# Graph layer on one core: a third set of gathered edge messages kept on chip, in four borrowed places and the eight old ones

## The chip, the cores and the metric

The kernel runs on one NeuronCore of a Trainium2 chip. Its time is the time of one execution in device microseconds (us). Runs of one kernel are compared with runs of the other on the same chip. Besides the runs there is one profiled execution of the kernel before, with a trace of every instruction.

## The reference

A graph transformer layer over 3125 nodes of 256 features, in float32. `_L0_mix_ref` is four layers of linear attention and a feed-forward net (256 to 1024 to 256), `_L0_ffn_ref` a last block of attention over 64 slices. This case is about the third part:

```python
def _L0_gnn_ref(x, W, edge_row, edge_col, edge_val):
    support = jnp.matmul(x, W)
    msgs = support[edge_col] * edge_val[:, None]
    out = jax.ops.segment_sum(msgs, edge_row, num_segments=N_NODES)
    return out
...
xn = _layernorm(x, axis=-1)
x = x + _L0_gnn_ref(xn, L0_gnn_W, src, dst, edge_weight) + _L0_mix_ref(xn[None], ...)[0]
x = x + _L0_ffn_ref(_layernorm(x, axis=-1)[None], ...)[0]
```

There are 50,000 edges. The sum over the edges (`out`) is wanted only after the last of the four layers, so its work can be spread between the matmuls of the layers.

## The kernel before, in words

Nodes are 25 tiles of 125, in five groups of five. PE (the matmul engine), DVE (vector), ACT (scalar), POOL (GpSimd) and SP (which loads weights) each run one fixed list of steps, which `program()` writes out by hand; they meet through counting semaphores.

**The edges.** During layer 0 the edges are sorted by destination tile into chunks of 128 (`edge_records`), read back into `REC`, and `support` is stored in DRAM as `support_rows`. From then on there are NCH = 416 chunks, taken in 104 sets of HU = 4. For each set:

- POOL issues four indirect DMAs (line 866), each of which gathers 128 rows of `support_rows` of 1 KB into one place of `MSG`. `MSG` has UNIT = 8 places, so two sets. Before the first gather of a set, POOL waits until the set two before it has been multiplied (`agg_ready`, which a matmul of line 1093 raises).
- DVE makes the 128 x 125 matrices `HOT` (line 1598), which hold an edge's weight in the column of its destination. They too are two sets deep: those of set s + 2 are made between the additions of set s.
- PE does `edge_mm(s)`: four multiplications (line 1093), `HOT` by `MSG`, into PSUM. In front of them it waits for `hot_ready`, then for `msgs0` or `msgs1` (all four gathers of that set have landed), and for PSUM banks that DVE has emptied (`agg_done`). float32 makes two MATMUL records of one multiplication, so a set is 8 records.
- DVE does `edge_add(s)`: four additions of PSUM into `AGG` (line 1625), with the four `HOT` of line 1598 between them.

**Where the sets stand.** They are put into slots between the steps of the layers: 3 sets in the fourth group's part (a turn) of layer 1, 9 in the fifth's, 7 and then 12 in each turn of layer 2, 7 and then 10 in each of layer 3. In a turn the slots lie between pieces of the feed-forward net (`up`, line 1056, `down`, line 1066), of the attention (line 936, 962) and transposes (line 909). The two engines that make work for the slots are POOL and DVE; POOL has nothing else to do in that time.

**What else the change names.** `WG` holds the weights of `support` (layer 0 only), `IOTA` the numbers 0 to 415, of which the first 125 serve `HOT` and all serve only layer 0's lists; the last 256 columns of `big` are not used before the last block, which writes its slices there. `GS` and `MS` hold small matrices of the attention until layer 3 has used them. `LBI` and `SSUM` are buffers of the last block that lie over such tensors.

Of the kernel before, what the change touches and what calls it, by code (L numbers as in the profile page):

```python
# [13 lines left out]
D = 256  # L14
T = 125
NT = N // T
# [11 lines left out]
HU = 4  # L28
UNIT = 2 * HU
EC = -(-E // (128 * UNIT)) * UNIT  # L30
NCH = -(-(E + NT * 127) // (128 * UNIT)) * UNIT
RC = NCH + 2 * HU
SET = 14
assert EC % (2 * SET) == 0
FH, FD, FG = 8, 64, 64
INNER = FH * FD
# [432 lines left out]
def before(sem, *key):  # L469

    return START[key][sem]


def until(sem, *key):

    return END_[key][sem]


def wait(eng, sem, value):

    if value > 0:
        eng.wait_ge(sem, value)
# [10 lines left out]
def gps_layer(nc, x, src, dst, ew, w_gnn, w_qk, w_vo, w_1, w_2, cols, b_o, b_2, w_fx, w_xt, w_slice,  # L493
# [3 lines left out]
    sup_d = nc.dram_tensor("support_rows", (N, D), F32).ap()  # L497
# [3 lines left out]
    with ExitStack() as ctx:  # L501
        def sb(name, shape, dt=F32):
            return ctx.enter_context(nc.sbuf_tensor(name, shape, dt))
# [4 lines left out]
        big = sb("big", [128, NT * INNER])  # L508
# [9 lines left out]
        W1 = sb("W1", [128, KC, FF])  # L518
        W2 = sb("W2", [128, FB, D])
        UT = [sb(f"UT{h}", [128, FB, n * T]) for h, (_, n) in enumerate(HALF)]  # L520
        WQK = sb("WQK", [128, KC, 2 * D])
        WVO = sb("WVO", [128, KC, 2 * D])
        WG = sb("WG", [128, KC, D])
# [10 lines left out]
        GS = sb("GS", [128, KC, D])  # L534
        CM = sb("CM", [128, D])
        MS = sb("MS", [128, KC, D])
# [25 lines left out]
        MSG = sb("MSG", [128, UNIT, D])  # L562
        SUP = MSG[0:T, 0:G, :]
        HOT = sb("HOT", [128, 2, HU, T])
        IOTA = sb("IOTA", [128, 416])
# [41 lines left out]
        CC, TEMP, TI, BXC, BSL = gn_[:, 0:128], gn_[:, 128:136], gn_[:, 136:144], gn_[:, 144:148], gn_[0:T, 148:148 + FG]  # L607
        BOE = BO8
        WXS = WVO[:, :, :]
        LBI = WG[0:T, :, :].rearrange("p k n -> p (k n)")  # L610
        WVF = KT0[:, 0:4 * D].rearrange("p (j c) -> p j c", j=4)
        XHF = [XHA, XHC]
        XTF = [buf[:, 0:KC * GW].rearrange("p (k n) -> p k n", k=KC) for buf in (XTQ, QZ0)]
        SNEG = [QM[:, i * FH:(i + 1) * FH] for i in range(3)]
        SSD = [QMS[:, 1, i * FH:(i + 1) * FH] for i in range(3)]
        SSUM = GS[0:T, :, :].rearrange("p k n -> p (k n)")
        WFX, YT = W1[:, :, 0:INNER], W1[:, :, INNER:2 * INNER]
        M2 = W2[:, 0:4, :]
        TB, TS, UB = u0[:, 0:512], u0[:, 512:768], u0[:, 768:1280]
# [38 lines left out]
        def row_bank(k):  # L658
            return ROW[k % 2]
# [13 lines left out]
            "out_done",  # L673
            "e_bucketed", "e_short", "e_rank"})
        sem = {n: ctx.enter_context(nc.semaphore(n)) for n in names}
        sem.update({f"msgs{p}": ctx.enter_context(nc.semaphore(f"msgs{p}")) for p in range(2)})
        sent = [ctx.enter_context(nc.semaphore(f"sent{i}")) for i in range(2)]
        block = ctx.enter_context(nc.Block())

        def agg_bank(i):  # L680

            return ACC[i // 2][0:T, (i % 2) * D:(i % 2 + 1) * D]
# [95 lines left out]
        def _(pool):  # L778
# [66 lines left out]
            for e in range(EC):  # L845
                i = (e // SET) % 2
                if e % SET == 0 and e >= 2 * SET:
                    pool.wait_ge(sent[i], 16 * SET * (e // (2 * SET)))
                pool.indirect_dma_start(rec_d, bass.IndirectOffsetOnAxis(ap=REC0[:, e, 3:4].bitcast(I32), axis=0),  # L849
# [10 lines left out]
            pool.wait_ge(sem["sup_stored"], 16 * NG)  # L860

            for n in range(NCH):
                h = (n // HU) % 2
                if n % HU == 0 and n >= UNIT:
                    pool.wait_ge(sem["agg_ready"], n - HU)
                pool.indirect_dma_start(MSG[:, n % UNIT, :], None, sup_d,  # L866
                                        bass.IndirectOffsetOnAxis(ap=REC3[:, n, 0:1].bitcast(I32), axis=0)).then_inc(sem[f"msgs{h}"], 16)


# [9 lines left out]
            def ssum(t):  # L879
                pool.wait_ge(sem["s_ready"], until("s_ready", "soft", t))  # L880
                if t > 1:
                    pool.wait_ge(sem["s_summed"], t - 1)
                pool.tensor_tensor(SSUM, S[:, 0, :] if t == 1 else SSUM, S[:, t, :], ALU.add).then_inc(sem["s_summed"], 1)

# [4 lines left out]
        def _(pe):  # L889
# [194 lines left out]
            def edge_mm(s):  # L1084

                p = s % 2
                pe.wait_ge(sem["hot_ready"], HU * (s + 1))
                pe.wait_ge(sem[f"msgs{p}"], 16 * HU * (s // 2 + 1))
                pe.wait_ge(sem["ms_done"], before("ms_done", "edge_mm", s))
                for i in range(HU):  # L1090
                    if i % 2 == 0:
                        wait(pe, sem["agg_done"], HU * (s - 1) + i + 2)
                    pe.matmul(agg_bank(i), HOT[:, p, i, :], MSG[:, p * HU + i, :], start=True,  # L1093
                              stop=True).then_inc(sem["agg_ready"], 1)

            def offset():
# [65 lines left out]
            def norms():  # L1162
# [3 lines left out]
                pe.wait_ge(sem["t_done"], until("t_done", "norm_f", NG - 1, NP - 1))  # L1166
                pe.matmul(TURN[0][:, :], ones[0:T, :], SSUM, start=True, stop=False)
                pe.matmul(TURN[0][:, :], ones[0:T, :], S[:, NT - 1, :], start=False, stop=True).then_inc(sem["n_ready"], 1)
# [55 lines left out]
            def put(n):  # L1224
# [13 lines left out]
            layers({  # L1238
                "norm_a": norm_a, "norm_c": norm_c, "turn_q": turn_q, "support": support, "keys": keys, "queries": queries,
                "ctx": context, "gt": gt, "cm": cm, "mm": mm_, "attend": attend, "up": up, "part": part, "down": down, "edge_mm": edge_mm,  # L1240
                "offset": offset, "listed": listed, "fold": fold, "norm_f": norm_f, "logit": logit, "token": token, "norms": norms,
                "sturn": sturn, "project": project, "mix": mix, "ranks": ranks, "turned": turned_ranks, "paired": paired, "put": put})
# [164 lines left out]
        def _(dve):  # L1407
            steps = [0]

            def step(ins):  # L1410

                ins.then_inc(sem["dve_step"], 1)
                steps[0] += 1
                dve.wait_ge(sem["dve_step"], steps[0])
# [221 lines left out]
            def rank(r):  # L1636

                two = ((2 * r, HIT, SCAN, PART[0]), (2 * r + 1, HIT2, SCAN2, PART[1]))
                hits = [counted(dve.tensor_scalar(hit, BKT16, BT[:, b:b + 1], None, ALU.is_equal)) for b, hit, _, _ in two]
                scans, parts = [], []  # L1640
                for n, (_, hit, scan, _) in enumerate(two):
                    dve.wait_ge(sem["e_rank"], hits[n])
                    scans.append(counted(dve.tensor_tensor_scan(scan, hit, hit, 0.0, ALU.add, ALU.bypass)))
                for n, (b, hit, scan, part) in enumerate(two):
                    dve.wait_ge(sem["e_rank"], scans[n])
                    parts.append(counted(dve.scalar_tensor_tensor(PLACE if b == 0 else part, scan, OFF[:, b:b + 1], hit, ALU.add,
                                                                  ALU.mult)))
                for n, (b, _, _, part) in enumerate(two):
                    if b:
                        dve.wait_ge(sem["e_rank"], max(parts[n], ranked[0] if n else 0))  # L1650
                        counted(dve.tensor_tensor(PLACE, PLACE, part, ALU.add))
                dve.wait_ge(sem["e_rank"], ranked[0])
                if r == RANKS - 1:
                    dve.sem_inc(sem["e_ranked"], 1)
# [30 lines left out]
            def heads(a):  # L1685
                return a.rearrange("p (h s) -> p h s", h=FH)

            def over(a, parts):

                return a.unsqueeze(2).broadcast_to([parts, FH, FG])  # L1690
# [15 lines left out]
            def folded(i):  # L1706
# [8 lines left out]
                elif i == 3:  # L1715
                    step(dve.tensor_tensor(heads(LBI), heads(bank[0:T, :]), BSL.unsqueeze(1).broadcast_to([T, FH, FG]), ALU.add))
                    ins = dve.tensor_tensor(heads(LBI), heads(LBI), over(TI[0:T, :], T), ALU.mult)
                elif i == 4:
# [33 lines left out]
            def zadd(t):  # L1752
# [4 lines left out]
                dve.wait_ge(sem["row_ready"], r + 1)  # L1757
                dve.tensor_tensor(S[:, t, :], row_bank(r)[0:T, :], LBI, ALU.add).then_inc(sem["row_done"], 1)
                dve.wait_ge(sem["row_done"], r + 1)
# [121 lines left out]
```

## Time and profile before

| | us |
|---|---|
| runs, median of 3 (lowest to highest) | 1741.93 (1741.71 to 1747.82) |
| the profiled execution, as timed | 1745.19 |
| its span, first to last instruction | 1743.1 |
| PE busy | 1567.7 |
| DVE busy | 1036.8 |
| POOL busy | 863.1 |
| ACT busy | 608.2 |

The span is what the trace accounts for; 2.1 us of the profiled execution lie around it. PE is busy for 90% of the span. The edge sets run from 677 us to 1530 us of it, one every 8.2 us on the average, far less evenly than that.

### The profile page before, as it was taken

What the parts mean: (1) busy time and instruction counts of PE and PEld (TensorE: products, weight loads), DVE (VectorE), ACT (ScalarE), POOL (GpSimd) and SP (SyncE); (2) the same over time, 40 slices, a digit from 0 to 9 for tenths busy, and PEclk for the clock granted to TensorE, in tenths of its full rate; (3) what the DMA queues carried; (4) which work ended last, traced back from release to release, by engine and by line L of the source; (5) the groups of instructions that cost most, each with busy time, mean ns of one, the idle gap of its engine ahead of it and who ended that gap; (6) DMA issues with size and microseconds to landing.
All of it is one profiled execution on the core that took longest, in us unless ns stands there. A gap on an engine that the chain in (4) does not pass through costs nothing.

```text
span 1743.1 us, 21842 instructions
## 1 busy us (share of the span) xinstructions
PE 1567.7 (90%) x6849; PEld 1207.3 (69%) x6849; DVE 1036.8 (59%) x2974; ACT 608.2 (35%) x1523; POOL 863.1 (50%) x892
## 2 busy tenths in 40 slices
PE   2787899999989999988898989897989899999998
PEld 1565677777767777767686777766767777874457
DVE  4986535444454455655676677765556666677541
ACT  6662533344333343322322323221331121146830
POOL 4306777777777774170345455567025465502310
PEclk9899999999999999999999999999999999999999
DMA  5101000000210002041222222223122222400002
GB/s 184 35 27 38 14 3 2 2 2 3 59 24 2 2 2 72 16 128 37 63 62 77 61 85 70 76 82 127 37 68 75 72 77 81 84 14 1 1 1 74
DMA packets 50258, 84.50 MB, mean 48 GB/s; under 512 B 21068, under 2 KB 34527, under 8 KB 49120
## 3 DMA queue, kind: packets, MB, share of 16 engines
q0 software_dynamic: 32656, 56.25, 11.7%
q1 hardware_dynamic: 17488, 26.86, 4.8%
q8 instruction: 56, 0.92, 0.2%
q14 instruction: 58, 0.48, 0.1%
HBM read 74.99 MB, written 8.07 MB: 48 GB/s over the span
## 4 chain that ended last, share of the span: by engine, by line
PE 77%; DVE 10%; ACT 4%; issue 4%; POOL 2%; DMA 1%; DVEq 1%; SPq 0%; ACTq 0%
PE P L1066 20%; PE P L1056 16%; PE P L1093 9%; PE P L936 8%; PE P L992 6%; PE P L962 4%; PE P L909 3%; PE P L1233 2%; PE P L1155 2%; PE P L1145 2%; DVE AGG L1625 2%; POOL MSG L866 2%; PE P L947 1%; PE P L987 1%; DVE ST L1422 1%
## 5 line engine op out<-in xcount | busy, mean ns | idle before, releaser
L866 POOL DMA_INDIRECT MSG<-support_rows,REC x416 | 402.2, 967 | 462.2 <-PE P L1093 339.0
L849 POOL DMA_INDIRECT edge_records<-REC x392 | 387.7, 989 | 123.3 <-issue 123.0
L1056 PE MATMUL P<-big,W 128*128 128x250 f32 (+1 forms) x1280 | 367.8, 436 | 13.5 <-ACT UT L1358 7.0
L1066 PE MATMUL P<-W,UT 128*125 128x256 f32 x1600 | 356.9, 380 | 0.4
L1066 PEld LDWEIGHTS P<-W,UT 128*125 128x125 f32 x1600 | 296.3, 188 | 48.3 <-issue 5.7
L1056 PEld LDWEIGHTS P<-big,W 128*128 128x128 f32 x1280 | 239.6, 193 | 107.5 <-issue 18.1
L1625 DVE TENSOR_TENSOR AGG<-P,AGG 125x256 f32 x416 | 176.3, 424 | 176.4 <-PE P L1093 159.6
L1358 ACT ACTIVATE UT<-P,COLS 128x375 f32<-128x375 f32 (+1 forms) x320 | 166.1, 522 | 278.2 <-PE P L1056 277.8
L1093 PE MATMUL P<-MSG,HOT 128*125 128x256 f32 x832 | 204.3, 389 | 33.1 <-DVE HOT L1598 11.7
L1250 ACT ACTIVATE big<-P,COLS 128x250 f32<-128x250 f32 (+1 forms) x240 | 110.4, 524 | 289.2 <-PE P L909 289.2
L1093 PEld LDWEIGHTS P<-MSG,HOT 128*125 128x125 f32 x832 | 154.9, 191 | 74.2 <-DVE HOT L1598 39.4
L1503 DVE TENSOR_TENSOR X<-P,X 125x512 f32<-125x512 f32 (+1 forms) x120 | 71.6, 600 | 185.8 <-PE P L1066 119.8
L1598 DVE TENSOR_SCALAR HOT<-IOTA,REC 128x125 f32<-128x125 f32 x424 | 152.2, 361 | 0.0
L936 PE MATMUL P<-MS,big 128*125 128x256 f32 x400 | 92.8, 385 | 8.2 <-DVE QZ L1527 4.4
L1350 ACT ACTIVATE big<-P 128x500 f32<-128x500 f32 (+1 forms) x60 | 30.4, 518 | 191.2 <-PE P L909 191.0
L936 PE MATMUL P<-WQK,big 128*125 128x256 f32 x400 | 95.3, 386 | 1.1 <-DVE QZ L1527 0.7
L962 PE MATMUL P<-big,WQK 128*128 128x375 f32 (+1 forms) x320 | 90.6, 435 | 4.9 <-ACT big L1250 3.5
L936 PEld LDWEIGHTS P<-MS,big 128*125 128x125 f32 x400 | 74.9, 190 | 22.8 <-issue 7.2
L936 PEld LDWEIGHTS P<-WQK,big 128*125 128x125 f32 x400 | 73.8, 189 | 16.4 <-DVE QZ L1527 3.1
L1526 DVE TENSOR_REDUCE QMS<-P 125x16 f32<-125x512 f32 (+1 forms) x60 | 35.8, 597 | 82.0 <-PE P L936 81.5
L962 PEld LDWEIGHTS P<-big,WQK 128*128 128x128 f32 x320 | 59.0, 192 | 33.6 <-issue 5.7
L1376 ACT ACTIVATE big<-big,QMS 125x64 f32<-125x64 f32 x200 | 66.7, 335 | 25.1 <-DVE QMS L1760 25.0
(236 smaller groups left out, 1816.6 us busy)
## 6 DMA issues: line engine op xcount, KB each, us to landing
W<-in_w SPq DMA_DIRECT2D x8, 1024.0 KB, 5.2
MSG<-support_rows,REC POOLq DMA_INDIRECT x416
edge_records<-REC POOLq DMA_INDIRECT x392, 2.1
AGG<-in_x SPq DMA_DIRECT2D x5, 625.0 KB
support_rows<-MSG SPq DMA_DIRECT2D x5, 625.0 KB
out<-X SPq DMA_DIRECT2D x6, 500.0 KB
WQK<-in_w_qk SPq DMA_DIRECT2D x8, 256.0 KB, 4.4
WVO<-in_w_vo SPq DMA_DIRECT2D x4, 512.0 KB, 3.4
```

The lines of the kernel that those rows point to most:

```text
L849: pool.indirect_dma_start(rec_d, bass.IndirectOffsetOnAxis(ap=REC0[:, e, 3:4].bitcast(I32), axis=0), REC0[:, e, :], None).then_inc(sent[i] ...
L866: pool.indirect_dma_start(MSG[:, n % UNIT, :], None, sup_d, bass.IndirectOffsetOnAxis(ap=REC3[:, n, 0:1].bitcast(I32), axis=0)).then_inc(s ...
L936: mm = pe.matmul(bank[0:T, i * D:(i + 1) * D], QT[:, k, at], weights(k), start=(k == 0), stop=(k == KC - 1))
L962: mm = pe.matmul(WIDE[n % 2][:, 0:part * T], WQK[:, k, D + m * 128:D + (m + 1) * 128], QT[:, k, (first + off) * T:(first + off + part) * T ...
L992: return pe.matmul(row_bank(r)[:, m * D:(m + 1) * D], KT[:, i, m * 128:(m + 1) * 128], xh[:, off + i, :], start=(i == 0), stop=(i == tiles ...
L1056: mm = pe.matmul(WIDE[n % 2][:, 0:tiles * T], W1[:, k, j * 128:(j + 1) * 128], KX[g % 2][:, k, off * T:(off + tiles) * T], start=(k == 0), ...
L1066: mm = pe.matmul(bank[0:T, i * D:(i + 1) * D], UT[h][:, j, at], W2[:, j, :], start=(j == 0), stop=(j == FB - 1))
L1093: pe.matmul(agg_bank(i), HOT[:, p, i, :], MSG[:, p * HU + i, :], start=True, stop=True).then_inc(sem["agg_ready"], 1)
L1250: ins = act.activation(out_[:, k, at], bank[:, k, :], ACT.Identity, bias=column(l, bias, k), scale=column(l, gain, k))
L1358: act.activation(UT[h][:, j, :], WIDE[n % 2][:, 0:tiles * T], ACT.Gelu, bias=column(l, B1, j)).then_inc(sem["wide_done"], 1)
L1598: dve.tensor_scalar(HOT[:, chunk // HU % 2, chunk % HU, :], IOTA[:, 0:T], rec[:, 1:2], rec[:, 2:3], ALU.is_equal, ALU.mult).then_inc(sem[" ...
L1625: dve.tensor_tensor(a, agg_bank(i), a, ALU.add).then_inc(sem["agg_done"], 1)
```

## The change

POOL may run three sets ahead of the matmuls instead of two. Gather n goes to place n mod 12: places 0 to 7 are `MSG` as before, places 8 to 11 are the two halves of `WG`, the last 256 columns of `big`, and columns 128 to 383 of `IOTA`. There are three landing semaphores in place of two. `LBI` moves from `WG` to `GS`, and `SSUM` from `GS` to `MS`, which are free by then. `HOT` stays two sets deep.

```diff
+AHEAD = 3
...
-        LBI = WG[0:T, :, :].rearrange("p k n -> p (k n)")
+        LBI = GS[0:T, :, :].rearrange("p k n -> p (k n)")
...
-        SSUM = GS[0:T, :, :].rearrange("p k n -> p (k n)")
+        SSUM = MS[0:T, :, :].rearrange("p k n -> p (k n)")
...
-        sem.update({f"msgs{p}": ctx.enter_context(nc.semaphore(f"msgs{p}")) for p in range(2)})
+        sem.update({f"msgs{p}": ctx.enter_context(nc.semaphore(f"msgs{p}")) for p in range(AHEAD)})
...
+        spare = [WG[:, 0, :], WG[:, 1, :], big[:, NT * INNER - D:NT * INNER], IOTA[:, 128:128 + D]]
+
+        def messages(n):
+
+            i = n % (AHEAD * HU)
+            return MSG[:, i, :] if i < UNIT else spare[i - UNIT]
...
             for n in range(NCH):
-                h = (n // HU) % 2
-                if n % HU == 0 and n >= UNIT:
-                    pool.wait_ge(sem["agg_ready"], n - HU)
-                pool.indirect_dma_start(MSG[:, n % UNIT, :], None, sup_d,
+                h = (n // HU) % AHEAD
+                if n % HU == 0 and n >= AHEAD * HU:
+                    pool.wait_ge(sem["agg_ready"], n - (AHEAD - 1) * HU)
+                pool.indirect_dma_start(messages(n), None, sup_d,
                                         bass.IndirectOffsetOnAxis(ap=REC3[:, n, 0:1].bitcast(I32), axis=0)).then_inc(sem[f"msgs{h}"], 16)
...
                 p = s % 2
                 pe.wait_ge(sem["hot_ready"], HU * (s + 1))
-                pe.wait_ge(sem[f"msgs{p}"], 16 * HU * (s // 2 + 1))
+                pe.wait_ge(sem[f"msgs{s % AHEAD}"], 16 * HU * (s // AHEAD + 1))
                 pe.wait_ge(sem["ms_done"], before("ms_done", "edge_mm", s))
                 for i in range(HU):
                     if i % 2 == 0:
                         wait(pe, sem["agg_done"], HU * (s - 1) + i + 2)
-                    pe.matmul(agg_bank(i), HOT[:, p, i, :], MSG[:, p * HU + i, :], start=True,
+                    pe.matmul(agg_bank(i), HOT[:, p, i, :], messages(s * HU + i), start=True,
```

No instruction is added, dropped or moved on any engine. What changes is where the gathers land and which wait stands in front of them. On POOL, the gathers before, from the reading back of the records on (`agg_ready` is the wait for the matmuls):

```order
L856 DMA REC<-edge_records 128x1696 [waits e_listed,sent1,sent0]
L866 DMA MSG<-support_rows,REC 128x256 [waits sup_stored,e_back]
L866 DMA MSG<-support_rows,REC 128x256 x7
L866 DMA MSG<-support_rows,REC 128x256 [waits agg_ready]
L866 DMA MSG<-support_rows,REC 128x256 x3
L866 DMA MSG<-support_rows,REC 128x256 [waits agg_ready]
```

The same place on POOL with the change (line 874 is the gather there):

```order
L864 DMA REC<-edge_records 128x1696 [waits e_listed,sent1,sent0]
L874 DMA MSG<-support_rows,REC 128x256 [waits sup_stored,e_back]
L874 DMA MSG<-support_rows,REC 128x256 x7
L874 DMA WG<-support_rows,REC 128x256 x2
L874 DMA big<-support_rows,REC 128x256
L874 DMA IOTA<-support_rows,REC 128x256
L874 DMA MSG<-support_rows,REC 128x256 [waits agg_ready]
L874 DMA MSG<-support_rows,REC 128x256 x3
```

Twelve gathers stand ahead of the first wait for a matmul where there were eight. On PE, the matmuls of the third set before, between the queries' matmuls (line 936) and a piece of `up` (line 1056):

```order
L936 MATMUL P<-WQK,big 125x256
L1093 MATMUL P<-MSG,HOT 125x256 [waits ms_done,agg_done,msgs0,hot_ready]
L1093 MATMUL P<-MSG,HOT 125x256
L1093 MATMUL P<-MSG,HOT 125x256 [waits agg_done]
L1093 MATMUL P<-MSG,HOT 125x256
L1056 MATMUL P<-big,W 128x250 [waits wide_done]
```

The same place on PE with the change (lines 936, 1093 and 1056 are 944, 1101 and 1064 there):

```order
L944 MATMUL P<-WQK,big 125x256
L1101 MATMUL P<-WG,HOT 125x256 [waits ms_done,agg_done,msgs2,hot_ready]
L1101 MATMUL P<-WG,HOT 125x256
L1101 MATMUL P<-big,HOT 125x256 [waits agg_done]
L1101 MATMUL P<-IOTA,HOT 125x256
L1064 MATMUL P<-big,W 128x250 [waits wide_done]
```

The set keeps its place. It reads the four borrowed places and waits for a semaphore of its own, `msgs2`; the waits for `hot_ready` and `agg_done` are the same as before.

## Rows read from the trace of the kernel before

**Rows 1.** The page: busy time of each engine, and the group of gathers

```profile
PE 1567.7 (90%) x6849; PEld 1207.3 (69%) x6849; DVE 1036.8 (59%) x2974; ACT 608.2 (35%) x1523; POOL 863.1 (50%) x892
...
L866 POOL DMA_INDIRECT MSG<-support_rows,REC x416 | 402.2, 967 | 462.2 <-PE P L1093 339.0
```

**Rows 2.** By line: edge matmuls, whole span, then 736 to 776, 1158 to 1216

```profile
L1093 PE MATMUL P<-MSG,HOT 128*125 128x256 f32 x832 | 204.3, 389 | 33.1 <-DVE HOT L1598 11.7 <-DMA MSG<-support_rows,REC 9.9 <-issue 7.9
...
L1093 PE MATMUL P<-MSG,HOT 128*125 128x256 f32 x68 | 18.1, 412 | 5.4 <-DMA MSG<-support_rows,REC 2.9 <-DVE HOT L1598 2.4
...
L1093 PE MATMUL P<-MSG,HOT 128*125 128x256 f32 x96 | 26.8, 426 | 14.0 <-DMA MSG<-support_rows,REC 7.0 <-DVE HOT L1598 3.8 <-DVE AGG L1625 3.1
```

**Rows 3.** Timeline, 1207 to 1214: start, us, what, [idle before, ended by]

```profile
1207.74 0.56 DVE L1598 TENSOR_SCALAR HOT<-IOTA,REC 128x125 f32<-128x125 f32 x1
1208.55 0.95 POOL L866 DMA_INDIRECT MSG<-support_rows,REC  x1 [0.31 <-issue]
1209.80 0.95 POOL L866 DMA_INDIRECT MSG<-support_rows,REC  x1 [0.30 <-issue]
1211.05 0.95 POOL L866 DMA_INDIRECT MSG<-support_rows,REC  x1 [0.30 <-issue]
...
1213.84 0.88 PE L1093 MATMUL P<-MSG,HOT 128*125 128x256 f32 x3 [1.40 <-DVE HOT L1598]
```

**Rows 4.** Line 866 on POOL: durations min/median/max in ns, its waits

```profile
L866 POOL DMA_INDIRECT MSG<-support_rows,REC x416: 940/946/1830, 663.2 to 1522.0; - x139
its engine sat idle before it (us, times) until:
  PE P L1093: 339.0, 40
  issue: 118.6, 375
```

**Rows 5.** By stretch: us, busy of each engine, PE clock, DMA

```profile
677.00:1530.00 853.00, 781.25 (x3471) 622.11 (x3470) 546.92 (x1635) 218.26 (x446) 394.60 (x408) 0.98 0.25 72
970.00:1054.00 84.00, 78.61 (x359) 63.23 (x359) 59.15 (x175) 24.39 (x48) 46.54 (x49) 1.00 0.25 76
```

**Rows 6.** Timeline of POOL: gathers that were held by a matmul

```profile
736.92 1.02 POOL L866 DMA_INDIRECT MSG<-support_rows,REC  x1 [37.06 <-PE P L1093]
...
752.25 0.94 POOL L866 DMA_INDIRECT MSG<-support_rows,REC  x1 [0.56 <-PE P L1093]
...
1166.29 0.95 POOL L866 DMA_INDIRECT MSG<-support_rows,REC  x1 [0.33 <-PE P L1093]
...
1171.72 0.94 POOL L866 DMA_INDIRECT MSG<-support_rows,REC  x1 [0.73 <-PE P L1093]
...
1182.20 0.94 POOL L866 DMA_INDIRECT MSG<-support_rows,REC  x1 [0.78 <-PE P L1093]
```

**Rows 7.** By stretch, as rows 5: three sets' matmuls, and one beside them

```profile
748.30:751.50 3.20, 3.05 (x7) 2.47 (x8) 0.68 (x2) 0.00 (x0) 2.59 (x3) 0.50 0.34 109
1168.10:1171.40 3.30, 3.30 (x9) 2.43 (x9) 1.49 (x5) 0.00 (x0) 2.28 (x3) 0.50 0.34 106
1178.40:1181.60 3.20, 3.20 (x8) 2.53 (x9) 1.05 (x4) 0.00 (x0) 2.41 (x3) 0.50 0.37 115
1174.40:1176.20 1.80, 1.80 (x9) 1.23 (x7) 0.56 (x2) 0.57 (x1) 1.50 (x2) 1.00 0.40 121
```

**Rows 8.** Timeline, 1108 to 1120: an edge set, DVE behind it, the next wait

```profile
1112.37 1.96 PE L1093 MATMUL P<-MSG,HOT 128*125 128x256 f32 x8 [1.74 <-issue]
...
1113.77 0.42 DVE L1625 TENSOR_TENSOR AGG<-P,AGG 125x256 f32 x1 [2.57 <-PE P L1093]
...
1119.17 1.13 PE L936 MATMUL P<-MS,big 128*125 128x256 f32 x4 [1.38 <-DVE X L1503]
```

**Rows 9.** Timeline of DVE: additions behind the first and second of the twelve

```profile
1165.45 0.42 DVE L1625 TENSOR_TENSOR AGG<-P,AGG 125x256 f32 x1 [0.36 <-issue]
...
1170.04 0.42 DVE L1625 TENSOR_TENSOR AGG<-P,AGG 125x256 f32 x1 [1.77 <-PE P L1093]
```

## The prediction

> **What bounds the kernel now.** I read the page first, for who is busy. PE works 1567.7 of the span's 1743.1 us, and no other engine reaches two thirds [rows 1]. So the question is in what remains of PE's time, and how much of it the messages cause. The groups by line give that: in front of the 832 records of edge matmuls PE stood idle for 33.1 us in all [rows 2]. The row names DVE's `HOT` as the first releaser, with 11.7 us, and the gathers with only 9.9 us [rows 2]. That must be looked at before it is believed, since `edge_mm` waits for several semaphores and the name is an inference.
>
> The timeline of one such wait settles it. At 1213.84 PE ends 1.40 us of idleness that is put down to `HOT` [rows 3]. But the four `HOT` of that set were made between the additions of the set two before it, and the last of these ended at 1207.74 + 0.56 = 1208.3 us, 5.5 us earlier. The last of the set's four gathers, on the other hand, ran from 1211.05 to 1212.0 on POOL [rows 3], and PE starts 1.8 us after its end. I checked this for every set where PE waited: the start is 1.8 to 1.9 us behind the end of the set's last gather in all of them but one, and `HOT` had been ready for 2.8 to 6 us. That 1.8 us is the flight of the last rows. So nearly all of the 33.1 us are waits for messages, whatever name they bear. The exception is the first set of a crowded stretch, at 1163.6 us, where 0.8 us belong to DVE.
>
> Why are the messages late? A gather keeps POOL for 0.946 us at the median, and 118.6 us over 375 times, so 0.32 us, pass between two [rows 4]; in the tight stretches they start 1.25 us apart [rows 3]. A set is 4 x 1.25 = 5.0 us of POOL. The mean room is larger: a turn of layer 2 gives its 12 sets 84.00 us, 7.0 us each [rows 5]. POOL is busy for 394.60 of the 853.00 us, and held back by the matmuls for 339.0 us [rows 4, 5]. So POOL is fast enough on the average, too slow when sets stand less than 5 us apart, and idle before just those places, because both its buffers are full. This is what a third buffer acts on.
>
> **The change part by part.** The instructions and their order stay; the terms are these.
>
> *The stretch at 736 to 776 us* (nine sets of layer 1's last turn), 5.4 us of waits [rows 2]. POOL starts it at 736.92 after 37.06 us in which the matmuls held it [rows 6]. With a third buffer the set that it gathers there has been gathered long before, and it starts with the next one. Everything later lands one set earlier, 5.0 us, as long as POOL is never held again; the one later hold, 0.56 against the usual 0.30 us [rows 6], goes too. That is 5.0 + 0.3 = 5.3 us. Is all of it useful? PE could take more: 5.4 us of waits and some 1.6 us of slow clock (below). So the last set is still bound by its landing, and the term is the landing's: **5.3 us**.
>
> *The stretch at 1158 to 1216 us* (layer 2's last turn, twelve sets for which `up`, the keys and little else stand between), 14.0 us of waits [rows 2]. POOL hardly pauses in it, so a third buffer gives one set once, not one at each wait. Its holds behind matmuls were 0.33, 0.73 and 0.78 us against 0.30 [rows 6], so 0.9 us of excess, which go. The last set, at 1213.84, lands 5.0 + 0.9 us earlier and is waited for with or without the change. **5.9 us**; the other 8 us or so of waiting stay.
>
> *All the other waits*: 33.1 - 5.4 - 14.0 = 13.7 us, at 15 places, none of whose stretches adds up to more than 2 us, so each is less than the 5.0 us that POOL gains. They vanish if DVE can follow. At 1112.37 PE's wait was 1.74 us and DVE's next addition had itself been idle for 2.57 us waiting for PE [rows 8], so it moves forward by all 1.74 us, and PE's next wait for DVE (1.38 us, at 1119.17) moves with it, and does not grow. The same holds at the others but one, 916.7 us, where DVE has no idle time; it has caught up by the next set, before PE needs it. **13.7 us**.
>
> *The clock.* In three of the sets behind waits the granted clock is 0.50, the level of 1.2 GHz: from 748.3, 1168.1 and 1178.4 us on, for the whole set, while one between them had 1.00; its 7 to 9 records took 3.1 to 3.3 us against 1.80 us for nine [rows 7], so some 1.6 us a set are lost. Each follows directly on a wait for messages. All three lie in the two stretches that I cost by landing, so their 4.8 us are inside the first two terms and add nothing.
>
> *Restart.* The first matmul after a wait is some 0.07 us longer than others; at 15 places 1.1 us. I take nothing for it, as a reserve against DVE (bounds 0 and 1.1).
>
> *The borrowed places and the moved buffers.* A gather into `WG`, `big` or `IOTA` is the same 128 rows of 1 KB, and PE reads any of them with the same shape. `LBI` and `SSUM` get other places with the same instructions. The row of before shows no cost of place to go by: below nothing is excluded, since no work is dropped; above, 0.1 us for each of the 34 borrowed sets would be 3.4 us on POOL, which has 339.0 us of holds to hide them in [rows 4]. I take 0. If that cover were gone, as in the stretch at 1158 to 1216, four borrowed sets would cost 0.4 us.
>
> Sum: 5.3 + 5.9 + 13.7 = **24.9 us**. The profiled execution took 1745.19 us, of which 2.1 lie around the span, which the change leaves alone. So 1720.3 us, 1.43% less; the median of the runs, 1741.93, lies 3.3 us below the profiled one, and 1.43% less than it is **1717 us**.
>
> **The rivals.** What a measurement of this kernel can tell from no change is about 0.5%, 8.7 us.
>
> *DVE takes the place of the messages.* `HOT` stays two sets deep and PSUM is emptied by DVE. Each set is four additions and four `HOT`, 3 us; in a turn with 12 sets DVE works 59.15 of 84.00 us [rows 5], which is far from full, but it comes in lumps. For it: in front of the first two sets of the crowded stretch DVE's additions had idled for 0.36 and 1.77 us only [rows 9], less than PE did there. Against it: those are the sets whose gain I don't count, and elsewhere DVE idled longer than PE. If half of the gain went into waits on DVE: 12.5 us less, 1729 us.
>
> *The name is right: it is `HOT`.* Then the messages are hidden anyway and nothing changes: 1742 us. The 11.7 us against 9.9 of [rows 2] speak for it, the timeline of [rows 3] against it.
>
> *It doesn't do what it says*, because POOL's pace and not its lead is what lacks. That is so in the crowded stretch, where I count it. If it were so everywhere, one could keep only about 5.3 + 5.9 us: 1731 us. The single waits of 1 to 2 us with idle POOL before them speak against it.
>
> *Slower: POOL itself gets slower.* Its gathers would now be made at other moments, further ahead, next to other DVE work. The rows show 0.946 us at the median and 1.830 us at worst [rows 4]. If the worst became the rule, a gather would be 1.83 + 0.30 = 2.13 us and a set 8.5 us; 104 sets are 886 us and do not fit into the 853 us of [rows 5]: 33 us later, 1775 us. It decides when a set takes more than the 7.0 us that a turn leaves it, so 1.75 us a gather against 1.25. Against it: POOL works beside a DVE that is busy for 64% of that time already, and the mean of all 416 is 0.967 us [rows 1], near the median. The Trainium skill (SBUF — State Buffer, "A bandwidth-pool intuition that's wrong") gives the reason such a thing could happen: GpSimd's descriptors and some DVE instructions use one port pair, held exclusively, and a DMA of 620 ns took some 3100 ns beside a DVE copy. By that figure, an estimate, a set would be 4 x 3.1 = 12.4 us and the kernel far slower; by the row it is a few gathers of 416, and the row decides.
>
> **How the numbers follow.** The gain as summed has a chance of 0.72. DVE taking half 0.11 and POOL's pace everywhere 0.05, both still faster by more than 0.5%. Hidden anyway, or eaten to within 0.5%, 0.08. Slower by over 0.5%: 0.04. So faster 0.88, same 0.08, slower 0.04. The likeliest case's own range: at best the restart's 1.1 us and a few us of slow clock that fall elsewhere today are gained as well, 1712 us; at worst 5 us stick on DVE, 1722 us. Up to the rivals that are still faster it reaches 1730. I give 1711 to 1730 us, which leaves out the two rivals at 1742 us and above and what would beat the best.
>
> **What would show it.** Right: idleness in front of the edge matmuls falls from 33.1 to about 8 us, nearly all of it between 1158 and 1216 us of today's time; POOL's holds by matmuls stay above 300 us; the busy times of DVE and ACT stay as they are; PE's other waits don't grow. Wrong: waits at the edge matmuls that end with DVE's additions, larger waits of lines 909 and 936 on DVE, gathers longer than 0.95 us at the median, or more stretches at a clock of 0.50, since these come after pauses and where they fall may change by chance. Three or four of them more or less would be 5 us.

## The result, and the profile after

| | before | after |
|---|---|---|
| 4 runs each, median (lowest to highest) | 1744.88 us (1741.71 to 1750.07) | 1715.76 us (1709.71 to 1724.71) |
| the profiled execution, as timed | 1745.19 | 1715.05 |
| its span | 1743.1 | 1712.9 |

The ratio is 0.9832, 95% interval 0.9801 to 0.9864: 1.7% faster. The forecast was 1717 us and 1.43%. A second series of the same kernel (below, "again") gave 0.9841, 0.9811 to 0.9871.

The page after, busy time of each engine, answers to [rows 1]:

```profile
PE 1558.4 (91%) x6849; PEld 1206.3 (70%) x6849; DVE 1036.4 (61%) x2974; ACT 607.1 (35%) x1523; POOL 865.3 (51%) x892
```

DVE, ACT and POOL do the same work. PE's busy time is 9.3 us shorter with the same instructions: part of a wait's cost is booked as work. By line, the edge matmuls after, one row for each tensor that holds messages, answer to the first of [rows 2]:

```profile
L1101 PE MATMUL P<-MSG,HOT 128*125 128x256 f32 x560 | 133.2, 380 | 5.5 <-DVE AGG L1633 3.9 <-DVE HOT L1606 1.4 <-issue 0.2
...
L1101 PE MATMUL P<-WG,HOT 128*125 128x256 f32 x136 | 35.3, 382 | 7.1 <-DMA IOTA<-support_rows,REC 3.0 <-DVE HOT L1606 2.6 <-DVE AGG L1633 1.5
...
L1101 PE MATMUL P<-big,HOT 128*125 128x256 f32 x68 | 20.4, 382 | 0.5 <-DVE AGG L1633 0.5
L1101 PE MATMUL P<-IOTA,HOT 128*125 128x256 f32 x68 | 20.2, 379 | 0.0
```

Idleness in front of them has fallen from 33.1 us to 5.5 + 7.1 + 0.5 = 13.1 us. The next two fences are busy times by stretch. The stage from the first to the last edge set, and the two stretches that the prediction costed by landing, before:

```profile
676.90:1529.50 852.60, 780.85 (x3469) 621.95 (x3468) 546.45 (x1633) 218.26 (x446) 394.60 (x408) 0.98 0.25 72
...
734.80:773.80 39.00, 33.59 (x140) 25.52 (x138) 23.26 (x69) 11.94 (x24) 27.79 (x30) 0.96 0.33 97
...
1158.40:1213.80 55.40, 41.49 (x163) 30.82 (x161) 33.84 (x105) 11.91 (x24) 41.06 (x45) 0.94 0.34 104
```

The same stage and the same sets after:

```profile
679.60:1502.20 822.60, 771.10 (x3469) 620.84 (x3468) 546.18 (x1633) 217.96 (x446) 394.23 (x406) 0.98 0.26 74
...
737.50:771.30 33.80, 31.59 (x139) 24.64 (x137) 23.50 (x70) 11.79 (x24) 24.01 (x26) 1.00 0.33 97
...
1145.30:1194.80 49.50, 38.67 (x163) 28.48 (x162) 33.65 (x104) 11.91 (x24) 35.99 (x39) 1.00 0.35 103
```

The stage is 30.0 us shorter, for 30.2 of the whole span. (The part ahead of it took 2.7 us more and the part behind it 2.9 us less. The kernels of the experiments with the old lead have that shorter part behind too, 210.6 and 210.8 us for 210.7 here and 213.7 in the kernel before, so that difference is none of the change's.) The nine sets of layer 1's last turn gave 39.0 - 33.8 = 5.2 us (5.3 forecast), the crowded stretch 55.4 - 49.5 = 5.9 us (5.9 forecast), and everything else 18.9 us (13.7 forecast). The three sets that ran at 1.2 GHz [rows 7] run at 2.4 GHz now: the mean granted clock of both stretches is 1.00.

Why everything else gave 5.2 us more than its waits shows at one of the fifteen places, the one of [rows 8]. Timeline of PE before (start, us, what): the records ahead of and behind the set at 1112.37:

```profile
1108.79 1.85 PE L1056 MATMUL P<-big,W 128*128 128x250 f32 x8
...
1114.17 0.59 PE L936 MATMUL P<-MS,big 128*125 128x256 f32 x2
```

The same place on PE after:

```profile
1097.74 1.85 PE L1064 MATMUL P<-big,W 128*128 128x250 f32 x8
1099.43 1.03 PE L1101 MATMUL P<-WG,HOT 128*125 128x256 f32 x4
...
1101.16 0.81 PE L944 MATMUL P<-MS,big 128*125 128x256 f32 x3
```

From the start of `up` to the start of the attention's matmul it was 1114.17 - 1108.79 = 5.38 us and is 1101.16 - 1097.74 = 3.42: 1.96 us, while the idleness was 1.74. After, the set starts at 1099.43, 0.16 us before the record ahead of it ends at 1099.59: matmuls overlap. A wait is counted from the end of the record ahead, and so loses this overlap as well; with the 0.07 us that the first matmul after it takes longer it costs 0.23 us beyond its idle time. Instruction by instruction, the waits outside the two stretches (fifteen, and four below 0.15 us) gave 18.2 us for 13.7 us of idleness, 0.24 us each. The remaining 0.7 us are a balance: between the waits some parts gained and others lost, up to 1.4 us, mostly where the clock was at 1.2 GHz in one of the two executions only. The trace models the ends of matmuls, so the 0.24 us, which go by starts, are firmer than their split into 0.16 and 0.07.

### The profile page after: what moved, and what is told of

It reads as the page before. It is cut to its first block, busy times and chain, and to the rows that moved or that the text cites. A ratio compares the mean times of both kernels' runs of the same rounds, so it can differ in the third digit from the quotient of the medians.

```text
span 1712.9 us, 21842 instructions
## 1 busy us (share of the span) xinstructions
PE 1558.4 (91%) x6849; PEld 1206.3 (70%) x6849; DVE 1036.4 (61%) x2974; ACT 607.1 (35%) x1523; POOL 865.3 (51%) x892
## 4 chain that ended last, share of the span: by engine, by line
PE 81%; DVE 9%; ACT 5%; issue 3%; DMA 1%; POOL 1%; DVEq 0%; SPq 0%; ACTq 0%
PE P L1074 20%; PE P L1064 17%; PE P L1101 9%; PE P L944 8%; PE P L1000 6%; PE P L970 5%; PE P L917 4%; PE P L1241 3%; PE P L1163 2%; PE P L1153 2%; DVE AGG L1633 2%; PE P L955 1%; PE P L995 1%; DVE ST L1430 1%; DMA AGG<-in_x 1%
## 5 line engine op out<-in xcount | busy, mean ns | idle before, releaser
L874 POOL DMA_INDIRECT MSG<-support_rows,REC x280 | 270.5, 966 | 357.4 <-PE P L1101 276.3
L1101 PE MATMUL P<-MSG,HOT 128*125 128x256 f32 x560 | 133.2, 380 | 5.5 <-DVE AGG L1633 3.9
L1101 PEld LDWEIGHTS P<-MSG,HOT 128*125 128x125 f32 x560 | 103.6, 187 | 26.6 <-DVE HOT L1606 6.9
L874 POOL DMA_INDIRECT WG<-support_rows,REC x68 | 65.4, 962 | 43.2 <-PE P L1101 26.1
```

What stands on the lines that cost most here:

```text
L874: pool.indirect_dma_start(messages(n), None, sup_d, bass.IndirectOffsetOnAxis(ap=REC3[:, n, 0:1].bitcast(I32), axis=0)).then_inc(sem[f"msg ...
L1101: pe.matmul(agg_bank(i), HOT[:, p, i, :], messages(s * HU + i), start=True, stop=True).then_inc(sem["agg_ready"], 1)
```

## The experiments

All ratios are to the kernel before, measured beside it.

**The places without the lead.** The twelve places and the three semaphores stay; POOL waits again for the set two before.

```diff
-                if n % HU == 0 and n >= AHEAD * HU:
-                    pool.wait_ge(sem["agg_ready"], n - (AHEAD - 1) * HU)
+                if n % HU == 0 and n >= UNIT:
+                    pool.wait_ge(sem["agg_ready"], n - HU)
```

> The twelve places and three landing semaphores stay, but the gathers of a set wait again until the set two before it has been multiplied, as in the kernel before. Theory (the lead is what gains, the places cost nothing): the time of the kernel before, ratio 1.00 within 0.4%, and about 33 us of idleness in front of the edge matmuls, at the same sets as before. Rival (something in the other places, the third semaphore or the moved LBI and SSUM gains or costs): a ratio that differs from 1 by more than 0.5%.

Measured: 1750.13 us against 1747.98, ratio 1.001 (0.9985 to 1.0035). The waits are back at the same sets, 16.3 + 17.5 + 0.2 = 34.0 us, as the edge matmuls by line show:

```profile
L1101 PE MATMUL P<-MSG,HOT 128*125 128x256 f32 x560 | 135.5, 385 | 16.3 <-DVE HOT L1606 7.6 <-DMA MSG<-support_rows,REC 6.3 <-issue 2.0
...
L1101 PE MATMUL P<-WG,HOT 128*125 128x256 f32 x136 | 36.4, 391 | 17.5 <-DMA IOTA<-support_rows,REC 6.1 <-issue 5.7 <-DVE HOT L1606 4.9
...
L1101 PE MATMUL P<-big,HOT 128*125 128x256 f32 x68 | 20.8, 388 | 0.2 <-DVE AGG L1633 0.2
```

So all of the gain is the lead. The borrowed places, the third semaphore and the moved `LBI` and `SSUM` cost nothing that can be told. `HOT` is two sets deep here and in the changed kernel alike; what vanishes with the lead cannot have been `HOT`.

**One set of messages.** `AHEAD = 1` in the changed kernel, nothing else.

> One set of messages only: a set's gathers start when the set before it has been multiplied. Theory (messages bound PE by a recurrence: landing = release + 0.3 + 4.7 of gathers + 1.85 us, or 5.0 us behind the previous set, whichever is later): with the gaps between sets taken from the trace before, that recurrence gives 314 us of waits at 84 sets against 30 us with two sets, so 284 us more; with 0.2 us a wait for the restart and some sets at half clock, 2030 to 2130 us. Rival (the waits were for HOT, messages hidden): under 1800 us.

Measured: 2164.55 us, ratio 1.2405 (1.2336 to 1.2474). The stage by stretch, and the edge matmuls by line:

```profile
684.50:1955.10 1270.60, 911.25 (x3469) 702.04 (x3468) 544.79 (x1635) 218.49 (x446) 399.52 (x412) 0.86 0.17 49
```

```profile
L1101 PE MATMUL P<-MSG,HOT 128*125 128x256 f32 x832 | 303.8, 529 | 324.1 <-issue 289.9 <-DMA MSG<-support_rows,REC 34.1
```

The recurrence holds: 324.1 us of idleness where it gave 314, at 81 places for 84. The time missed its range by 35 us, because what comes with the waits was put too low: the stage grew by 418 us, 291 us of it idleness before the edge matmuls and 130 us in PE's busy time. The mean granted clock fell from 0.98 to 0.86, which over 1270.6 us is some 160 us of full-speed time more than before is lost, in part while PE is idle. With one set the messages do bind, as the recurrence has it.

**Two sets of messages, crowding taken away.** The kernel before with four sets moved from layer 2's last turn to the first turns of layers 2 and 3.

```diff
-TURN_SETS = {(1, 3): 3, (1, 4): 9, (2, 0): 7, **{(2, g): 12 for g in range(1, NG)}, (3, 0): 7, ...
+TURN_SETS = {(1, 3): 3, (1, 4): 9, (2, 0): 9, **{(2, g): 12 for g in range(1, NG - 1)}, (2, 4): 8, (3, 0): 9, ...
```

> The kernel before, two sets ahead, but four of the twelve sets of layer 2's last turn are moved to the first turns of layers 2 and 3 (7 to 9 each). Theory (that turn is crowded, POOL's pace of 5.0 us a set bounds it): most of its 14 us of waits and both its half-clock sets go, 13 to 17 us faster than before, 1727 us, ratio 0.990 to 0.993; the other 19 us of waits stay. Rival (the waits move with the sets into the first turns): ratio 0.997 or more.

Measured: 1743.02 us against 1747.98, ratio 0.9995 (0.9971 to 1.0019): no gain that can be told. The theory missed, and the ratio is the rival's. A set of layer 2's first turn, by the timeline:

```profile
858.05 3.32 PE L1093 MATMUL P<-MSG,HOT 128*125 128x256 f32 x7 [3.45 <-DMA MSG<-support_rows,REC]
```

A set of layer 2's second turn, and in front of it the second of its four gathers:

```profile
943.29 0.94 POOL L866 DMA_INDIRECT MSG<-support_rows,REC  x1 [2.23 <-issue]
...
948.58 3.01 PE L1093 MATMUL P<-MSG,HOT 128*125 128x256 f32 x7 [3.87 <-issue]
```

The waits of the last turn fell from 14.0 us to 4.0, but 3.4 and 2.6 us appeared early in the two first turns: with two sets of lead, sets that are put closer together there wait there. A wait of 1.8 us in the second turn grew to 3.9, and that is not the work of the moved sets: POOL paused for 2.23 us between two gathers of that set, and the profile shows nothing that it waited for. (The kernel before has such a pause too, 2.34 us at 944.91, where no matmul waited for it.) What causes it stays open. All edge matmuls together had 31.8 us of idleness against 33.1.

The four kernels that follow ran on one chip, beside the kernel before at 1741.86 us.

**The changed kernel again.**

> The changed kernel once more, as the mark for the three others on this chip: ratio to the kernel before 0.980 to 0.986.

Measured: 1714.47 us (1711.31 to 1720.11), ratio 0.9841 (0.9811 to 0.9871).

**Four sets of messages.** A new tensor for the fourth set, made room for by small buffers that lie over others; one of them, `BFX`, now lies over `WG` and is loaded behind the last edge set.

```diff
-AHEAD = 3
+AHEAD = 4
...
+        MORE = sb("MORE", [128, HU, D])
...
-        BFX = sb("BFX", [1, INNER])
+        BFX = WG[0:1, :, :].rearrange("p k n -> p (k n)")
...
-        spare = [WG[:, 0, :], WG[:, 1, :], big[:, NT * INNER - D:NT * INNER], IOTA[:, 128:128 + D]]
+        spare = [WG[:, 0, :], WG[:, 1, :], big[:, NT * INNER - D:NT * INNER], IOTA[:, 128:128 + D],
+                 *(MORE[:, i, :] for i in range(HU))]
```

> Four sets ahead instead of three, with a tensor of 4 KB a partition for the fourth (made room for by laying BFX, BT, PAST_B, AMX and ASUM over buffers that are free when they are used). Theory (each further buffer gives one set period, 5 us, once in a crowded stretch): of the 7.8 us that are still waited at the last sets of layer 2's last turn some 5 go, and the 1.3 us in layer 1; with restarts 7 us less than the changed kernel, ratio to it 0.996. Rival (POOL's pace alone: no gain, waits stay 12 to 13 us). Rival (DVE is next): waits on additions of DVE grow from 3 us to more than 6.

Measured: 1703.75 us (1702.32 to 1707.48), ratio 0.9772 (0.9745 to 0.9799); to the changed kernel 0.9772 / 0.9841 = 0.9930. That is more than was expected, 10.7 us by the medians. The two profiled spans, 1710.5 and 1703.4, differ by 7.1 us, but not all of it is the fourth set: instruction by instruction 4.7 us lie in the crowded turn and 1.0 in layer 1's last turn, together 5.7 of the 7 forecast. Another 1.2 us lie near 940 us, where "again" had a granted clock of 0.50 from 936.1 to 942.9 and this kernel 0.75 in the same stretch, which nothing here ties to the fourth set. What PE still waits for, by the waits:

```profile
PE P L1103 <- DVE AGG L1635: 5.8, 12, 0.8
```

Of the 7.2 us in front of the edge matmuls these are DVE's, and 1.44 us at the last set of the crowded turn are messages. DVE's share was 3.8 us with three sets, and 4.8 in the trace of "again", so it grew, but it did not eat the gain.

**Three sets, crowding taken away**: the changed kernel with the `TURN_SETS` above.

> The changed kernel, with four of the twelve sets of layer 2's last turn moved to the first turns of layers 2 and 3 (7 to 9 each). Theory: the 8 us of waits for messages and the 2 us for DVE in that turn go, with restarts 9 to 11 us less than the changed kernel, ratio to it 0.994 to 0.995. Rival (the sets meet a busy DVE in the first turns, which wait there instead): ratio to it 0.998 or more, with waits of PE on DVE in the first turns of layers 2 and 3.

Measured: 1708.55 us (1698.00 to 1713.28), ratio 0.9794 (0.9759 to 0.9828); 0.9952 to the changed kernel. The direction is that of the theory, the size not settled: the intervals overlap. In the profile, 5.2 us of idleness remain before the edge matmuls of 10.3 in that of "again". Two of its six runs, the profiled one at 1698.21 us and one at 1698.00, had mean clocks of 0.983 and 0.985 and the other four, 1707.44 us and more, 0.975 to 0.979, so part of its scatter goes with the clock. The rival's sign is there as well, though small: PE waits 0.96 us for DVE in the first turn of layer 2 and as much in that of layer 3, where it waited for nothing in "again".

**Four sets and the moved slots.**

> Both: four sets ahead and the moved slots. Theory: no wait for messages is left anywhere, 1.5 us less than the moved slots alone, some 11 us less than the changed kernel; idleness in front of the edge matmuls under 2 us in all. So the fourth buffer gains nothing that can be told once the slots are spread. Rival (the fourth buffer has a worth of its own): 5 us less than the moved slots alone.

Measured: 1704.47 us (1701.42 to 1710.86), ratio 0.9779 (0.9749 to 0.9809). No message is waited for any more: the 3.8 us before the edge matmuls are four pairs of waits for DVE. The expectation of under 2 us of idleness missed by these waits. It is not faster than four sets alone. It is 4.1 us faster than the moved slots alone by the medians, between the 1.5 of the theory and the 5 of the rival, and the intervals overlap: whether the fourth set still has a worth once the slots are spread is not settled.

Both "four" and "slots" beat the changed kernel in the median, but only the interval of "four" lies clear of it. Four sets, 2.3% faster than the kernel before, has the lowest median; the last two kernels cannot be told from it.

## Why the prediction was right, and where it was off

*Where the idleness comes from.* Right. The releasers' names were not believed, the gathers' ends were. (The trace has the starts 1.74 to 2.07 us behind them, a little wider than the 1.8 to 1.9 stated.) "places" and "one" show it on the chip: with the old lead and the new places the waits return, with one set they grow to 324 us.

*One set period, once, for each crowded stretch.* Right in both: 5.2 for 5.3 and 5.9 for 5.9 us. The slow clock of three sets lay inside these terms, as said. In the crowded stretch the timeline shows how. POOL's last hold after the change, which answers to the one at 1166.29 in [rows 6]:

```profile
1153.17 0.94 POOL L874 DMA_INDIRECT WG<-support_rows,REC  x1 [0.94 <-PE P L1101]
```

Both are ended by the multiplication of the same set, and both lie 7.9 us into the stretch. Before, it let POOL begin a set's gathers, and two holds followed; now it lets POOL begin those of the set behind that one, and none follows. That is one set, 5.0 us, and the 0.9 us of later holds. This hold itself did not go, it grew from 0.33 to 0.94 us, because POOL came to it earlier. A fourth set of messages repeats the gain: 4.7 us of the span in the crowded stretch, where 5 were forecast.

*All the other waits.* The mechanism was right and the size too small. They vanished wholly, but gave 18.2 us and not 13.7. The failed step is the restart: "I take nothing for it", with bounds of 0 and 1.1 us. It counted the longer first matmul and overlooked that in an uninterrupted row the matmul starts 0.16 us before the end of the one ahead. At 19 places the two together were 4.5 us, outside the bounds. With it the sum would have been 29.4 us for a measured 30.2 of span. That the median still came within 1.3 us of the forecast 1717 is luck in part: the medians of the four runs each differ by 29.1 us, and the forecast went from 1741.93, the median of three, where all four give 1744.88.

*DVE can follow.* Right where it was claimed, and PE's other waits did not grow: outside the edge matmuls it idled for 142.3 us of the span before and 141.4 after. But a sign that the prediction had put under "wrong" came, waits at the edge matmuls that end with DVE's additions. Timeline of PE and DVE in the crowded stretch after, at a set whose messages had landed:

```profile
1153.05 0.42 DVE L1633 TENSOR_TENSOR AGG<-P,AGG 125x256 f32 x1
...
1153.62 1.10 PE L1101 MATMUL P<-MSG,HOT 128*125 128x256 f32 x4 [0.72 <-DVE AGG L1633]
...
1154.47 0.42 DVE L1633 TENSOR_TENSOR AGG<-P,AGG 125x256 f32 x1
...
1154.95 1.13 PE L1101 MATMUL P<-MSG,HOT 128*125 128x256 f32 x4 [0.23 <-DVE AGG L1633]
```

PE waits for the second and the fourth addition of the set before, 0.72 + 0.23 us. It does so at four sets after the change; one of them had such a pair before too (0.79 + 0.23 us, at 1163.56), so 2.9 of the 3.8 us are new. (That set is the second of the twelve, behind one at 1158.36; [rows 9] and the prediction count it as the first, which changes no number.) In the two stretches the messages set the end anyway, so it cost nothing yet. It is why the idleness left was 13.1 us and not about 8: 3.8 are these, 1.3 belong to the stretch of layer 1, whose last set was said to be bound by its landing but was left out of that count, and 8.0 are the forecast 8.

*POOL.* Its holds by matmuls fell from 339.0 to 302.4 us, above the 300 named, and the gathers kept their median:

```profile
L874 POOL DMA_INDIRECT MSG<-support_rows,REC x280: 940/946/2192, 666.1 to 1486.2; - x140
L874 POOL DMA_INDIRECT WG<-support_rows,REC x68: 940/946/2025, 676.2 to 1472.2; - x68
L874 POOL DMA_INDIRECT big<-support_rows,REC x34: 942/946/1811, 678.7 to 1473.4; - x34
L874 POOL DMA_INDIRECT IOTA<-support_rows,REC x34: 942/946/994, 679.9 to 1474.7; - x34
  PE P L1101: 302.4, 42
```

The sum is 865.3 us against 863.1. The rival in which POOL slows down was wrong, by the row. What makes the few long gathers can be read from the timeline. The longest after the change, and DVE beside it:

```profile
914.37 1.49 DVE L1543 TENSOR_TENSOR XTQ<-XTQ,QMS 125x1280 f32<-125x1280 f32 x1
914.49 2.19 POOL L874 DMA_INDIRECT MSG<-support_rows,REC  x1 [0.30 <-issue]
```

It began while DVE was in an operation of 1.49 us on 125x1280 elements, and ended at 916.68, 0.82 us behind that operation's end at 915.86. This holds for every gather over 1.05 us, 11 of 416 before and 11 after: each began during such an operation (lines 1498 and 1535 before, 1506 and 1543 after; `P` is in none of them, so they read and write SBUF alone) and ended 0.81 to 0.82 us behind its end. Reductions of nearly the same length on the same tensors (line 1541) held none: the gathers that began during them took 0.95 us at most. The change moved the gathers against these operations, so the worst is 2.19 us instead of 1.83. The Trainium skill (SBUF — State Buffer, "A bandwidth-pool intuition that's wrong") has a DMA issued by GpSimd grow from some 620 to 3100 ns beside a DVE `tensor_copy`, because it waits until DVE lets go of a shared port. The trace agrees that such a gather waits for DVE's operation to end. How long it waits follows from what is left of the operation, so here 1.49 + 0.82 = 2.3 us is the most to be expected, an estimate from these rows, and nothing near 3.1 us was seen.

*The rivals.* `HOT` as the cause is refuted by "places" against the changed kernel: of the 11.7 us that bore its name 4.0 are left, and `HOT` was not touched. POOL's pace everywhere is refuted by the 18.2 us. DVE in place of the messages happened to the 2.9 new us, about a ninth of the 24.9 us and not half.

## What to carry to other kernels

When a producer is fast enough on the average and its consumer still waits in bursts, one more buffer is worth one producer period in each burst that keeps the producer busy, and the whole wait in the others; the trace of before gives both, if the end of the last transfer is compared with the start of the wait and not the name beside it. Price each wait of PE that goes at its idle time plus the restart, here 0.24 us. More lead and a flatter spread of the bursts replace each other only in part: spreading without lead gained nothing that can be told here, lead without spreading gained most.

## What the runs showed of the hardware that I had not expected

- An interrupted row of float32 matmuls lost 0.24 us beyond the idle time: 0.16 us of overlap between records and 0.07 us of a longer first one.
- 324 us of short waits, spread over 81 places, brought 130 us more of PE busy time with the same instructions and a mean granted clock of 0.86 in place of 0.98.
- A gather that POOL issued during a DVE operation of 1.49 us on 125x1280 elements was held until 0.81 to 0.82 us behind the end of that operation, 11 times in each of the two traces; one that began within 0.02 us of the operation's start was not held; beside DVE's additions and `HOT`, of 0.34 to 0.57 us, and beside its reductions of about 1.5 us, none was over 1.05 us.
- Runs of one kernel scattered by up to 17.5 us (the kernel before, 1738.96 to 1756.42). The changed kernel's run of 1724.71 us had a mean clock of 0.973 and that of 1709.71 one of 0.982; 0.009 of 1715 us is 15 us. That the clock is the whole of the scatter was not shown.
